# An attention unit's output split straight from its PSUM bank by ScalarE and VectorE

**Trace summary.** One profiled execution on the slowest core, in us unless ns is written; L12 is line 12 of the kernel. 1 busy time (PEld: TensorE's weight loads), 2 busy tenths in 40 slices (PEclk: granted clock), 3 DMA queues, 4 the chain that ended last, 5 costly groups with the idle time before them and its releaser, 6 DMA issues. The chain is left out here.

```text
span 1406.0 us, 24349 instructions
## 1 busy us (share of the span) xinstructions
PE 1326.1 (94%) x8020; PEld 1100.0 (78%) x8020; DVE 840.0 (60%) x1871; ACT 793.5 (56%) x1964; POOL 760.9 (54%) x532
## 2 busy tenths in 40 slices
PE   6599999999999999999999999999999689999997
PEld 5478878877887788788878887887878467788886
DVE  2767676665757665857676767667675445333233
ACT  4477657565756575657566755766556244423232
POOL 0566556655756565756565656765665134524242
PEclk9799999999999999999999999999999899999999
DMA  6000001000000100000001000000002100000000
GB/s 183 0 17 16 9 3 44 16 9 8 12 16 9 38 24 1 9 16 16 8 2 46 16 8 1 9 1 9 1 9 106 55 1 1 16 1 16 1 16 15
DMA packets 22958, 27.53 MB, mean 20 GB/s; under 512 B 3488, under 2 KB 20128, under 8 KB 22448
## 3 DMA queue, kind: packets, MB, share of 16 engines
q1 hardware_dynamic: 22832, 25.93, 5.9%
HBM read 23.83 MB, written 2.10 MB: 18 GB/s over the span
## 5 line engine op out<-in xcount | busy, mean ns | idle before, releaser
L873 POOL TENSOR_TENSOR probs<-probs,row_rec 128x128 f32<-128x128 f32 (+7 forms) x256 | 328.5, 1294 | 257.0 <-DVE row_rec L804 256.9
L586 PE MATMUL o_bank<-pt,v 128*128 128x512 f32 (+3 forms) x768 | 290.3, 490 | 0.0
L697 ACT ACTIVATE probs<-s_bank,row_negmax 128x128 f32<-128x128 f32 (+7 forms) x256 | 189.5, 740 | 110.4 <-DVE row_negmax L799 109.9
L799 DVE CUSTOM_DVE_ANT_0 s_bank<-s_bank,causal 128x128 f32<-128x128 f32 (+7 forms) x256 | 194.5, 762 | 66.8 <-PE s_bank L558 63.9
L571 PE MATMUL ring<-ident,probs 128*128 128x128 f32 x1152 | 182.9, 276 | 5.8 <-DVE pt L809 4.5
L571 PEld LDWEIGHTS ring<-ident,probs 128*128 128x128 f32 x1152 | 142.9, 143 | 56.8 <-issue 35.5
L558 PE MATMUL s_bank<-k_th,q_th 128*128 128x512 f32 (+3 forms) x384 | 162.9, 424 | 3.8 <-ACT probs L697 2.2
L586 PEld LDWEIGHTS o_bank<-pt,v 128*128 128x128 f32 x768 | 129.2, 190 | 40.1 <-issue 26.9
L809 DVE TENSOR_TENSOR pt<-ring,tri 128x512 f32<-128x512 f32 (+3 forms) x256 | 117.5, 482 | 46.8 <-PE ring L577 45.8
L558 PE MATMUL s_bank<-k_tl,q_th 128*128 128x512 f32 (+3 forms) x384 | 134.8, 351 | 0.0
L558 PE MATMUL s_bank<-k_th,q_tl 128*128 128x512 f32 (+3 forms) x384 | 134.6, 351 | 0.0
(11 more groups left out here) (186 smaller groups left out, 3305.9 us busy)
## 6 DMA issues: line engine op xcount, KB each, us to landing
k_room<-_attn_hidden_states_dram SPq DMA_DIRECT2D x8, 512.0 KB, 4.5
wq_raw<-in_L_attn_Wq_dram SPq DMA_DIRECT2D x8, 512.0 KB, 3.8
wo_raw<-in_L_attn_Wo_dram SPq DMA_DIRECT2D x16, 256.0 KB, 2.7
xs<-_attn_hidden_states_dram SPq DMA_DIRECT2D x1, 2048.0 KB, 10.8
out_dram<-z SPq DMA_DIRECT2D x4, 512.0 KB, 2.9
q_room<-in_up_dram SPq DMA_DIRECT2D x1, 1792.0 KB, 7.0
k_room<-in_up_dram SPq DMA_DIRECT2D x1, 1792.0 KB, 11.6
down_raw<-in_down_dram SPq DMA_DIRECT2D x1, 1792.0 KB, 7.0
```

The lines of the kernel that those rows point to most:

```text
L586: pe.matmul(o_bank[:, a:], v_sb[g][:, j, :], pt[:, n % RING, a:], start=(n == 0), stop=False, skip_group_check=True).then_inc(sems["pv"], 1)
L697: act.activation(probs[i][:, :], s_bank[t % 2][:, 0:(i + 1) * P], ACT.Exp, scale=-1.0, bias=neg_max[:, i:i + 1], accum_out=row_sum[:, i:i ...
L799: dve.tensor_tensor_reduce(scores, scores, causal[:, T - (i + 1) * P:], -1.0, 3e38, ALU.add, ALU.min, neg_max[:, i:i + 1]).then_inc(sems[" ...
L873: pool.tensor_tensor(probs[i][:, :], probs[i][:, :], row_rec[:, i:i + 1].to_broadcast([P, (i + 1) * P]), ALU.mult).then_inc(sems["norm"], 1)
```

**Timings so far.**

| what | value |
|---|---|
| median of 3 runs | 1410.62 us (1409.36 to 1411.41) |
| profiled execution | 1407.82 us, its span 1406.0 us |
| TensorE busy (PE) | 1326.1 us, 94% |
| VectorE (DVE) | 840.0 us, 60% |
| ScalarE (ACT) | 793.5 us, 56% |
| GpSimd (POOL) | 760.9 us, 54% |
| mean granted TensorE clock | 0.98 of full speed |
| ScalarE copy to `o_raw`, 64 times | median 0.600 us |
| ScalarE copy to `o_h`, 64 times | median 0.634 us |
| GpSimd subtraction to `o_l`, 64 times | mean 1.538 us |

**Task.**

```python
y = jnp.einsum('bhqk,bkhd->bqhd', attn, sv)
o = 0.5 * y + 0.5 * o_gla
o = o.reshape(b, n, H * D).astype(hidden_states.dtype)
return o @ Wo
```

**Modification.** At C ScalarE now reads the bank, halves it and writes `o_h` directly; it first waits until the projection that still reads the old `o_h` is through. At O VectorE reads the bank a second time and writes `o_l` as half the bank minus `o_h`. `o_raw` and GpSimd's step are gone. The next unit's P0 waits for VectorE's `o_l`, and so does the output projection.

```diff
--- before.py
+++ after.py
@@ -150,7 +150,7 @@
     if name == "C":
         return ("CARRY", unit)
     if name == "O":
-        return ("O_SPLIT", unit)
+        return ("O_LOW", unit)
     if name in ("Wkv", "Wq"):
         return ("W_SPLIT", name[1:], og)
     kind, n = name[:-1], int(name[-1])
@@ -194,7 +194,7 @@
         name = step[0]
         if g == 0:
             return True
-        if name in ("TURN", "PV", "CARRY", "O_SPLIT", "WO_SPLIT", "OUT_PROJ"):
+        if name in ("TURN", "PV", "CARRY", "O_LOW", "WO_SPLIT", "OUT_PROJ"):
             return True
         if name in ("Q_GATE", "Q_NORM", "Q_ROPE", "Q_ROPE_SUM", "Q_MAX"):
             return step[1] > h
@@ -223,7 +223,7 @@
         "QG_TURN": {"ring_full": 1, "ring_act": 1}, "OUT_PROJ": {"ring_full": 1, "ring_dve": 1},
         "SCORES": {"scores": 1}, "ROW_MAX": {"row_max": 1}, "EXP": {"exp": 1},
         "ROW_RECIP": {"row_recip": 1}, "NORM": {"norm": 1}, "PV": {"pv": 1},
-        "CARRY": {"o_full": 1, "o_act": 1}, "O_SPLIT": {"split_act": 1, "split_pool": 1}, "WO_SPLIT": {"wo_act": 1, "wo_dve": 1},
+        "CARRY": {"o_full": 1, "o_high": 1}, "O_LOW": {"o_low": 1}, "WO_SPLIT": {"wo_act": 1, "wo_dve": 1},
         "K_MAX": {"k_dve": 1, "k_act": 2}, "K_LN": {"k_act": 1}, "K_EXP": {"k_act": 1}, "K_GATE": {"k_dve": 1}, "K_RECIP": {"k_dve": 1},
         "K_DECAY": {"k_dve": 1, "k_act": 1, "k_pool": 1}, "K_SCALE": {"k_pool": 1}, "K_GROWTH": {"k_act": 1},
         "K_ROPE": {"k_dve": 1, "k_pool": 2}, "K_ROPE_SUM": {"k_dve": 2},
@@ -233,8 +233,8 @@
 
 
 PRODUCED = {
-    "tensor": ("ring_full", "scores", "pv", "o_full"), "scalar": ("ring_act", "exp", "o_act", "k_act", "q_act", "w_act", "split_act", "wo_act"),
-    "vector": ("ring_dve", "state_hop", "row_max", "row_recip", "k_dve", "q_dve", "w_dve", "wo_dve"), "gpsimd": ("norm", "k_pool", "q_pool", "split_pool"),
+    "tensor": ("ring_full", "scores", "pv", "o_full"), "scalar": ("ring_act", "exp", "o_high", "k_act", "q_act", "w_act", "wo_act"),
+    "vector": ("ring_dve", "state_hop", "row_max", "row_recip", "k_dve", "q_dve", "w_dve", "wo_dve", "o_low"), "gpsimd": ("norm", "k_pool", "q_pool"),
 }
 
 
@@ -307,7 +307,6 @@
         neg_max, row_sum, row_rec = (sb(f"row_{n}", [P, NT]) for n in ("negmax", "sum", "rec"))
         RING = 4
         pt = sb("pt", [P, RING, QW])
-        o_raw = sb("o_raw", [P, NU, QW])
         o_h, o_l = (sb(f"o_{n}", [P, PAIR, T], F32R) for n in "hl")
 
         s_bank = [psum(f"s_bank{i}", [P, T]) for i in range(2)]
@@ -580,7 +579,7 @@
                 if name == "PV":
                     (g, h, u), n, j = step[1:]
                     if n == 0:
-                        wait("o_act")
+                        wait("o_low")
                     wait_at(*turns[n])
                     a = max(j - UNIT * u, 0) * P
                     pe.matmul(o_bank[:, a:], v_sb[g][:, j, :], pt[:, n % RING, a:], start=(n == 0), stop=False,
@@ -599,7 +598,7 @@
                     last.then_inc(sems["o_full"], 1)
                 if name == "OUT_PROJ":
                     r = step[1]
-                    wait("split_pool")
+                    wait("o_low")
                     wait("wo_dve")
                     passes = [(i, h, o, w) for i in range(2) for h in range(PAIR) for o, w in ((o_h, wo_h), (o_h, wo_l), (o_l, wo_h))]
                     for k, (i, h, o, w) in enumerate(passes):
@@ -702,15 +701,10 @@
                 if name == "CARRY":
                     g, h, u = step[1]
                     wait("o_full", 1)
-                    wait("split_pool")
-                    act.activation(o_raw[:, u, :], o_bank[:, :], ACT.Copy, scale=0.5).then_inc(sems["o_act"], 1)
+                    act.wait_ge(sems["ring_dve"], tally["ring_dve"].base + projected.get(u, 0))
+                    act.activation(o_h[:, h % PAIR, u * QW:(u + 1) * QW], o_bank[:, :], ACT.Copy, scale=0.5).then_inc(sems["o_high"], 1)
                 if name == "OUT_PROJ":
                     projected[step[1] // (NT // 2 // NU)] = tally["ring_dve"].n + 1
-                if name == "O_SPLIT":
-                    g, h, u = step[1]
-                    wait("o_act")
-                    act.wait_ge(sems["ring_dve"], tally["ring_dve"].base + projected.get(u, 0))
-                    act.activation(o_h[:, h % PAIR, u * QW:(u + 1) * QW], o_raw[:, u, :], ACT.Copy).then_inc(sems["split_act"], 1)
                 if name == "WO_SPLIT":
                     pair, g = step[1:]
                     act.wait_ge(w_in["o"], 16 + 16 * pair + groups_before(b, p, g) * 32)
@@ -753,6 +747,11 @@
                     high, low, scale = (k_h, k_l, SCALE) if name[0] == "K" else (q_h[i % 2], q_l[i % 2], None)
                     part = (slice(None), slice(r * 512, (r + 1) * 512))
                     low_part(low[part], high[part], scale)
+                if name == "O_LOW":
+                    g, h, u = step[1]
+                    part = (slice(None), h % PAIR, slice(u * QW, (u + 1) * QW))
+                    wait("o_high")
+                    dve.scalar_tensor_tensor(o_l[part], o_bank[:, :], 0.5, o_h[part].bitcast(F32), ALU.mult, ALU.subtract).then_inc(sems["o_low"], 1)
                 if name == "GATE_SUM":
                     r = step[1]
                     dve.tensor_scalar(k_cum[:, 4 * r:4 * r + 4, :], bank4, -GATE_LIMIT, GATE_LIMIT, ALU.max, ALU.min).then_inc(sems["ring_dve"], 1)
@@ -871,11 +870,6 @@
                     i = UNIT * u + t
                     pool.wait_ge(sems["row_recip"], tally["norm"].at(1))
                     pool.tensor_tensor(probs[i][:, :], probs[i][:, :], row_rec[:, i:i + 1].to_broadcast([P, (i + 1) * P]), ALU.mult).then_inc(sems["norm"], 1)
-                if name == "O_SPLIT":
-                    g, h, u = step[1]
-                    part = (slice(None), h % PAIR, slice(u * QW, (u + 1) * QW))
-                    wait("split_act", 1)
-                    pool.tensor_tensor(o_l[part], o_raw[:, u, :], o_h[part].bitcast(F32), ALU.subtract).then_inc(sems["split_pool"], 1)
                 if name == "K_DECAY":
                     wait("k_act", 1)
                     wait("k_dve")
```

**Outcome.** Change in run time: +2.4%.

The kernel with the change takes 1443.74 us (median of 4 runs, 1442.27 to 1445.89), against 1409.99 before: ratio 1.0244, 95% interval 1.022 to 1.0268. It is slower by 34 us. The profiled execution took 1445.89 us, its span 1443.9.

A forecast was written before the change was run, and what follows sets the result against it. The prediction took TensorE to set the pace in attention, with only its waits for VectorE able to move the time. It summed 1410.6 + 9 - 1.3 - 3 to about 1415 us, range 1405 to 1425.

The forecast's parts named there:

- What holds TensorE up: Attention stage: TensorE sets the pace, busy 501.27 of 510 us; work off ScalarE or GpSimd almost worthless, only VectorE waits matter.
- The place: End of units (2, 1): the one place without slack, VectorE already late, TensorE waiting 7.7 us in seven places; eight counted.
- The failed step: the size of the wait there: End of units (2, 1): VectorE 1.15 us later, TensorE's wait for low parts of K grows by that; eight places, 9 us.
- The sign of the GpSimd term: Fewer GpSimd passes beside VectorE should make the kernel faster by a few us, put at 3 us.
- The load rival: Experiments' rival, no chance given: the kernel pays for VectorE's added work as such, 64 x 0.69 = 44 us, wherever it stands.
- The end of the attention: Last projection starts about 1.4 us after the bank is full instead of 2.69, giving back 1.3 us.
- Elsewhere: Other units: TensorE has work between a unit's end and the bank's next use, so nothing was counted.
- The strongest way to the other side: Relieved GpSimd shortens VectorE's long passes, waits vanish: 7.7 plus 1.3 us off, about 1402 us; faster given 0.22.

**Why the prediction was wrong.**

Forecast were 1415 us, 1405 to 1425; measured were 1443.74. The direction was right, and the time lies far above the range.

**The main cause of the slower time** is one place, passed seven times: the end of units (2, 1), the second half of a group's third head, where VectorE is late already. It accounts for 30.7 of the 37.9 us by which the profiled span grew. There VectorE now waits for ScalarE's high part of the unit's output and takes the low part before it adds the rotated terms of the next query, in two halves. That shifts the addition by 1.1 us. Its second half meets a GpSimd pass of 2.79 us, the gating of the next query, which has itself moved up from 3.78 to 1.73 us behind ScalarE's copy because GpSimd lost its subtraction in front of it. This half, 0.68 us when nothing hinders it and 1.96 before the change, then lasts 2.84 us; TensorE waits 2.84 us instead of 0.45 for a bank of the ring (the PSUM banks of all transposes and projections), which VectorE reads right behind the addition; TensorE's granted clock falls to 0.50 (1.2 of 2.4 GHz), and the next 4.40 us of work take 6.77.

**What holds TensorE up.** The prediction said that TensorE sets the pace, that the work taken off ScalarE and GpSimd is worth almost nothing, and that only its waits for VectorE can move the time. That held for the waits: ScalarE's busy time fell by 36.2 us and GpSimd's by 105.7, and the kernel became slower. Two things that act through these waits were left out: when GpSimd's next pass now starts, and TensorE's clock behind a wait.

**The place.** It named the end of units (2, 1) as the one place without slack. That held; it counted eight passes, and the trace has seven.

**The failed step: the size of the wait there.** It said that TensorE's wait for VectorE's low parts of K "grows by about" the 1.15 us by which VectorE starts later, so 9 us in all. The late start is as forecast, 1.11 us in the stretch shown, but the stretch grew by 4.77, and not in that wait: over the seven places the wait for the low parts of K fell from 7.7 to 5.9 us, and the one just ahead of it, for the ring bank behind the addition, grew from 4.2 to 20.4. To the 1.11 came 0.42 and 0.87 us by which the two halves of the addition last longer beside GpSimd's passes, and 2.37 us of half clock. The runs show both additions. With the change as it is, but GpSimd's gating pass held back until VectorE has added, the kernel took 1416.11 us, and the seven stretches cost 2.8 us. With the change as it is, but three unused matmuls put into each of TensorE's seven waits, the clock stayed at 1.00 and the kernel took 1426.64 us, 17.1 less, with VectorE as late as ever. The shares overlap, since without the collision the wait is short and the clock falls in fewer of the stretches (three of seven were 12.6 us long, the others about 11; before the change two were).

The late start alone is not worth 1.15 us either. With the gating pass held back, the ring bank came 3.58 us behind the start of ScalarE's copy in the seventh place, against 3.34 before the change: 0.24 us more. Before the change the second half of the addition had itself lost time beside GpSimd's normalization (1.96 us for 0.68), and starting later it no longer did. So the 1416.11 us of that run, so near the forecast, do not bear out its sum.

**The sign of the GpSimd term.** It gave 3 us back because fewer GpSimd passes run beside VectorE; no row of the kernel before gave that size. In the place that counts the opposite happened: GpSimd, with one pass less, reached its next one earlier, and this fell on VectorE's addition. Elsewhere no gain of this size shows.

The Trainium skill, page "SBUF — State Buffer", section "Who interferes with whom", says that a VectorE instruction with two inputs in SBUF contends with a GpSimd instruction that reads SBUF, and that the port pair which the two share is locked, not divided. The trace agrees: the addition with both inputs in SBUF started second, took 2.84 us and ended 0.57 us after GpSimd's pass, its usual length being 0.68. VectorE's new low part, with one input in PSUM, took 0.670 to 0.693 us in all 64 places, also inside a GpSimd pass.

**The load rival.** VectorE's added 44 us are not what is paid. With all of them kept and only the order changed at the end of units (2, 1), the addition first and the low part behind it, the kernel took 1421.03 us; with none of them, but VectorE made to wait for ScalarE's high part, the kernel before took 1434.97 instead of 1409.59. Nor does the later release of the output bank cost anything: TensorE stood idle 0.0 us ahead of its products into that bank.

**The end of the attention** was forecast to gain 1.3 us, and did: from the start of ScalarE's copy to the last projection's first matmul it took 2.69 us before and 1.42 after.

**Elsewhere** the prediction counted nothing; about 7 us were lost there, 3.6 at units (3, 1) and 2.4 at units (1, 1) the larger parts. Of the 3.6, 2.5 lie in two places where TensorE waited 0.96 and 1.07 us for VectorE's product with the cosines; the kernel before has no such wait there. The cause of the rest stays open.

The strongest way to the other side, that a relieved GpSimd would let VectorE's passes run shorter and end near 1402 us, has its mechanism right, the two engines hinder each other, and its result wrong, since it depends on which passes meet.

**What to carry to other kernels.**

When a step moves between engines, look at the next step of the engine that it leaves: it starts earlier, and may now meet an operation that it never met. Price a late start by what the late operations will run beside, not by the delay alone, and price a TensorE wait of a few microseconds by the work behind it at half clock, which here cost 2.37 us behind a wait of 2.84. In an ordered engine, put an operation that waits for others behind the urgent ones: changing the order of two VectorE steps took back 22.7 of 34 us here.

**What the runs showed of the hardware.**

- The time for which VectorE is held up by GpSimd stands in the profile as busy time of VectorE: 2.84 us for an addition that else takes 0.68, with no idle time ahead of it. The median of that line is 0.684 us and its maximum 2.836, and with GpSimd's gating pass held back the maximum is 0.686.
- Between two GpSimd passes VectorE gets its turn: before the change the addition ended 0.55 us after one pass, while the next, begun already, took 1.72 us; the shortest of its 64 takes 1.26.
- TensorE's clock can fall behind waits of about 1 us and less, but not each time. Each of the seven places has two waits, the second of 0.69 to 1.15 us. With a first wait of 2.84 to 2.97 us the clock fell in all seven; with 1.76 to 1.90 in five (wait alone on the kernel before) and with 1.04 to 1.31 in five (addition first); with 0.69 to 0.82 in three (gating pass held back); with 0.45 to 0.72 in two (the kernel before, 12.55 us at a mean clock of 0.86 against 10.88 at 1.00 with the same waits).
- More matmuls can be faster: 21 added ones, in waits, took 17.1 us off.
